# Moving the second attention's value and key products to other stages, and rounding all gate chunks on GpSimd

**Trace summary.** The page is one execution under the profiler, slowest core; times in us unless marked ns, Lnnn a source line. Parts: engine busy times, 40 slices in busy tenths (PEclk is TensorE's granted clock), DMA queues, the critical chain, the costliest instruction groups (busy, mean ns, idle before and its releaser), DMA issues. The chain is left out here.

```text
span 1080.0 us, 20169 instructions
## 1 busy us (share of the span) xinstructions
PE 932.2 (86%) x6641; PEld 827.9 (77%) x6641; DVE 783.9 (73%) x1572; ACT 604.1 (56%) x1047; POOL 303.9 (28%) x460
## 2 busy tenths in 40 slices
PE   5699999999399998502799956999999989999998
PEld 4578888887288776302689946999999977998898
DVE  4458888876478899898798624777777859666671
ACT  4257777776377588698386434666666534222230
POOL 5213333321199087500024121111111114111210
PEclk9889999999699999855799977999999988999999
DMA  6845555541233187687113566656656410001001
GB/s 186 249 122 148 146 146 146 148 128 41 103 132 156 59 272 241 227 276 250 67 68 139 197 162 143 150 124 124 124 124 124 102 40 1 20 21 39 19 19 40
DMA packets 100661, 135.69 MB, mean 126 GB/s; under 512 B 42727, under 2 KB 76519, under 8 KB 98167
## 3 DMA queue, kind: packets, MB, share of 16 engines
q1 hardware_dynamic: 99686, 132.61, 43.9%
q10 hardware_dynamic: 608, 1.18, 0.5%
q0 software_dynamic: 304, 1.10, 0.3%
HBM read 69.73 MB, written 45.82 MB: 107 GB/s over the span
## 5 line engine op out<-in xcount | busy, mean ns | idle before, releaser
L2738 ACT ACTIVATE f_h<-bank,f_b 128x512 f32<-128x512 f32 x64 | 43.4, 690 | 113.1 <-PE bank L43 64.7
L41 PE MATMUL bank<-f_xt_hi,f_w_all 128*128 128x512 f32 x192 | 78.2, 407 | 7.0 <-DMA f_xt_lo<-x_spill 5.0
L746 DVE TENSOR_REDUCE a_maxima<-bank 128x4 f32<-128x308 f32 x128 | 60.3, 471 | 29.7 <-PE bank L812 28.2
L681 ACT ACTIVATE a_prob<-bank 77x512 f32<-77x512 f32 x128 | 72.4, 588 | 13.4 <-PE bank L837 13.0
L43 PE MATMUL bank<-f_xt_hi,f_w_all 128*128 128x512 f32 x192 | 77.2, 402 | 0.0
L42 PE MATMUL bank<-f_xt_lo,f_w_all 128*128 128x512 f32 x192 | 77.1, 401 | 0.0
L834 PE MATMUL bank<-a_stack,a_kb 96*77 96x256 f32 x256 | 72.7, 307 | 0.6 <-ACT a_mt L674 0.5
L43 PE MATMUL bank<-f_w_hi,f_h_lo 128*128 128x256 f32 x256 | 72.6, 283 | 0.0
L42 PE MATMUL bank<-f_w_lo,f_h_hi 128*128 128x256 f32 x256 | 72.5, 283 | 0.0
L41 PE MATMUL bank<-f_w_hi,f_h_hi 128*128 128x256 f32 x256 | 72.0, 281 | 0.0
L1930 POOL TENSOR_SCALAR f_gcode<-f_hid,f_codes 128x768 int16<-128x768 f32 x24 | 58.8, 2460 | 37.3 <-DVE f_codes L1596 24.3
(11 more groups left out here) (319 smaller groups left out, 3145.9 us busy)
## 6 DMA issues: line engine op xcount, KB each, us to landing
u_spill<-f_ubuf SPq DMA_DIRECT2D x48, 256.0 KB, 2.6
f_w_all<-u_spill SPq DMA_DIRECT2D x24, 512.0 KB, 5.3
a_stack<-a_queries SPq DMA_DIRECT2D x16, 512.0 KB, 4.8
a_q_max<-a_q_hi SPq DMA_DIRECT2D x30, 256.0 KB, 4.5
a_kb<-a_key_spill SPq DMA_DIRECT2D x96, 77.0 KB, 2.7
xres<-in_x SPq DMA_DIRECT2D x16, 256.0 KB, 4.2
a_queries<-a_q_hi SPq DMA_DIRECT2D x16, 256.0 KB, 3.4
a_queries<-a_q_lo SPq DMA_DIRECT2D x16, 256.0 KB, 3.7
```

The lines of the kernel that those rows point to most:

```text
L41: nc.tensor.matmul(out, w_hi, m_hi, start=start, stop=False)
L681: act.activation(prob[0:S, n % 4, :, :].rearrange("p a b -> p (a b)"), (S0, S1)[n % 2][0:S, :], ACT.Exp, scale=SCALE).then_inc(probs, 1)
L746: dve.tensor_reduce(maxima[:, t, 4 * k:4 * k + 4], MX[:, 0:4 * SE].rearrange("p (h s) -> p h s", s=SE)[:, :, 0:S], AX.X, ALU.max).then_inc ...
L2738: act.activation(h[:, n % 2, :], hbank[n % 4][:, :], ACT.Gelu, bias=b1[:, n:n + 1]).then_inc(h_ready, 1)
```

**Starting point.**

| what | before |
|---|---|
| median of 3 runs | 1075.92 us |
| profiled execution: its own time | 1081.99 us |
| profiled execution: span | 1080.0 us |
| PE / DVE / ACT / POOL busy in the span | 932.2 / 783.9 / 604.1 / 303.9 us |
| PE busy, 240 to 300 us (end of the first attention) | 42.1 of 60 us |
| PE busy, 460 to 500 us (second rounding in the FFN) | 0.0 of 40 us |
| PE busy, 530 to 630 us (down products, keys, values) | 97.3 of 100 us |

**Computes.**

```
x = x + tanh(g_xattn[0]) * attention0(layernorm(x), ctx)     # 16 heads of 16
x = x + tanh(g_ffn[0])   * quantised_ffn(layernorm(x))       # 256 -> 768 -> 256
x = x + tanh(g_xattn[1]) * attention1(layernorm(x), ctx)     # 8 heads of 64, inner 512
x = x + tanh(g_ffn[1])   * butterfly_ffn(layernorm(x))       # 256 -> 1024 -> 256

# attention1: what the change moves
k = context @ Wk ; v = context @ Wv          # need neither x nor the first block
# quantised_ffn: act_qdq takes its scale from the maximum of the whole tensor
up = act_qdq(x @ qdq(w_up).T) ; gate = act_qdq(x @ qdq(w_gate).T)
sig = fixed_qdq_u16(sigmoid(gate)) ; gate = act_qdq(gate * sig)
out = act_qdq(gate * up) @ qdq(w_down).T
```

**Patch.** The values of the second attention are made in the first attention's lead-in and first slots, by 20 halves of which each is one of the two contraction chunks of one product, and stored to DRAM from staging rows. The context's parts and Wk are copied to a tile of their own (`kept`) in a late slot, and the twelve keys are made in the closing order of the first attention. The quantised down weights are turned before those of gate and up. The FFN's down stage loses both, and the tiles of the second attention are laid out anew, so that the values are fetched there as soon as the last code is made. GpSimd rounds all 32 gate chunks, with two operations instead of one; ScalarE makes every second uint16 conversion instead of every fourth.

```diff
@@ first attention, lead-in
                 load(sp, 2, 0)
+                sp.dma_start(raw[:], late["wqkv"][:, 2 * inner1:3 * inner1]...).then_inc(raw_in, 16)
...
-                sp.wait_ge(kb_stored, 32)
-                for n, w in enumerate(("w_gate", "w_up")):
-                    sp.dma_start(fw[...], ffn[w]...).then_inc(fw_in, 16)
-                sp.dma_start(fw[...], ffn["w_down"]...).then_inc(fw_in, 16)
...
                 for b in range(B):
+                    if b == QUERY_AT[1]:
+                        pe.wait_ge(raw_split, 1)
+                        pe.wait_ge(k_done, len(KJ))
+                        for n in range(DC):
+                            half_value(pe, n)
+        def half_value(pe, n):
+            i, kc = n // DC, n % DC
+            at = v_rows(i)
...
+            last = three_passes(nc, v_bank(i)[0:at.stop - at.start, 0:inner1], c_hi[:, kc, at], c_lo[:, kc, at],
+                                wv_hi[kc], wv_lo[kc], kc == 0, kc == DC - 1)
@@ first attention, orders of the slots
-        PE_EARLY = "xt mx0 mx1 mx2 mx3 mx4 mx5 mx6 q0 mx7 q1 mt".split()
-        ACT_EARLY = "xt xn mt q1".split()
+        PE_EARLY = "xt u2 u3 mx0 u4 mx1 u5 mx2 u6 mx3 u7 mx4 u8 mx5 u9 mx6 q0 mx7 q1 mt".split()
+        ACT_EARLY = "xt e1 e2 xn e3 e4 mt q1".split()
-        SP_SLOT = "xl qw vb k0 qr k1".split()
+        PE_FIRST = "s0 s1 xt u10 mx0 u11 s2 s3 mx1 u12 s4 q0 u13 mx2 p1 s5 mx3 u14 p3 s6 mx4 u15 s7 mx5 u16 t0 q1 u17 mx6 p5 t1 mx7 u18 u19 mt t2 p7".split()
+        ACT_FIRST = "s0 s1 xt s2 e5 s3 p1 s4 e6 s5 p3 e7 s6 q1 e8 s7 xn p5 e9 mt p7".split()
+        PE_LAST = "key0 t3 key1 key2 at0 key3 key4 pr0 pr1 key5 key6 key7 key8 key9 key10 key11".split()
+        ACT_LAST = "key0 st2@14 key1 at0 key2 key3 key4 key5 key6 key7 st2 key8 key9 key10 key11".split()
+        DVE_LAST = "key0 norm key1 as am@14 key2 key3 key4 pu st1 key5 key6 key7 key8 am key9 key10 key11".split()
+        SP_SLOT = "xl qw vb k0 qr k1 keep".split()
+        SP_EARLY = "xl qw vb k0 qr k1 e0 e1 e2 e3 e4 fw0".split()
+        SP_FIRST = "xl qw vb k0 qr k1 e5 e6 e7 e8 e9 fw1 fw2".split()
+        KEEP_AT = {"keep": B - 4, "rk": B - 3, "sk": B - 3}
-            slot(B, 0, pre=False, far=False, ahead=False, front=False, middle=False)
-            slot(B + 1, 1, pre=False, far=False, ahead=False, front=False, middle=False, back=False)
+            for what in closing:
+                name, _, at = what.partition("@")
+                at = int(at or B - 1)
+                step(name, at, at % 2)
@@ first FFN, gate chunks
-            ACT_CODES = list(range(0, NG, 4))
-            ACT_SIGMA = list(range(2, NG, 4))
+            ACT_SIGMA = list(range(1, NG, 2))
-                    pool.tensor_scalar(gcode[:, i % NC, :], gate_part(i), codes[:, SG:SG + 1], None,
-                                       ALU.mult).then_inc(pool_gcoded, 1)
+                    pool.tensor_scalar(gcode[:, i % NC, :], gate_part(i), codes[:, SG:SG + 1], 1.0, ALU.mult,
+                                       ALU.mult).then_inc(gcoded, 1)
@@ first FFN, down products
                 for b in range(B):
                     prod(b)
-                    for n in range(NK):
-                        if KEYS_AT[n] == b:
-                            key_product(n)
-                    for i in range(NV):
-                        if VALUES_AT[i] == b:
-                            value_product(i)
@@ the same, SyncE
+                weight("wq")
+                weight("wo")
+                sp.wait_ge(ocoded, late["values_free"])
+                for half in range(2):
...
+                    sp.dma_start(late["values"][0:S, bs, :, :]..., late["v_dram"][...]...)
-                fetch_values(0, NV)
-                fetch_values(1, NV)
```

More of the change, by code:

```diff
@@ L127, in stacked_attention @@
             "p (b c s) -> p b c s", c=C, s=SE) for n in range(2))
-        values = sb("values", [P, B, HEADS, PITCH])
+        with ExitStack() as room:
+            values = room.enter_context(nc.sbuf_tensor("a0_values", [P, B, HEADS, PITCH], F32))
+        kept = sb("kept", [P, B * HEADS * PITCH], F32R)
+        raw = sb("raw", [P, DC, env["late"]["inner"]])
         kb = sb("kb", [P, 2, 2, PAIRS, SE], F32R)
@@ L223, in stacked_attention @@
         fw = keys_then_fw[:, 0:3 * FW]
+        late, first = env["late"], env["first"]
+        inner1, heads1 = late["inner"], late["heads"]
+        dv1, C1 = inner1 // heads1 + 1, inner1 // P
+        N_CTX = DC * B * S
+        flat_w = [first_ffn.w_all[:, n, :, :, :].rearrange("p a c n -> p (a c n)") for n in range(2)]
+        flat_d = [x[:].rearrange("p f d -> p (f d)") for x in (first_ffn.d_hi, first_ffn.d_lo)]
+        c_hi, c_lo = (x[:, 0:N_CTX].rearrange("p (c n) -> p c n", c=DC) for x in flat_w)
@@ new lines, in stacked_attention @@
+        wv_hi, wv_lo = ([flat_d[n][:, DC * 2 * inner:DC * 2 * inner + inner1], flat_w[n][:, N_CTX:N_CTX + inner1]]
+                        for n in range(2))
+        kept_hi, kept_lo = (kept[:, n * N_CTX:(n + 1) * N_CTX].rearrange("p (c n) -> p c n", c=DC) for n in range(2))
+        wk_hi, wk_lo = (kept[:, 2 * N_CTX + n * DC * inner1:2 * N_CTX + (n + 1) * DC * inner1].rearrange(
+            "p (c n) -> p c n", c=DC) for n in range(2))
+        NV1, NSTAGE = -(-B * S // P), 6
+        KEYS1 = [(c, b0, nb) for b0, nb in ((0, 6), (6, 6), (12, 4)) for c in range(C1)]
@@ new lines, in stacked_attention @@
+        NK1 = len(KEYS1)
+        v_at = keys_then_fw.shape[1] - NSTAGE * heads1 * dv1
+        v_stage = keys_then_fw[:, v_at:].rearrange("p (n h v) -> p n h v", n=NSTAGE, h=heads1)
+        k_stage = [(q_hi[:, n, :, :].rearrange("p c t -> p (c t)"), q_lo[:, n, :, :].rearrange("p c t -> p (c t)"))
+                   for n in range(2)]
+        k_stage.append((xt_hi[:].rearrange("p c t -> p (c t)"), xt_lo[:].rearrange("p c t -> p (c t)")))
+        NKS = len(k_stage)
+        raw_in, raw_rounded, raw_split, ones_made = (sem(x) for x in ("raw_in", "raw_rounded", "raw_split", "ones_made"))
@@ new lines, in stacked_attention, with v_rows, v_bank @@
+        v1_sum, v1_done, c_kept = sem("v1_sum"), sem("v1_done"), sem("c_kept")
+        v1_saved = [sem(f"v1_saved{n}") for n in range(NSTAGE)]
+        k1_sum, k1_rounded, k1_done = sem("k1_sum"), sem("k1_rounded"), sem("k1_done")
+        def v_rows(i):
+            return slice(i * P, min((i + 1) * P, B * S))
+        def v_bank(i):
+            return (T1, PV, O0, O1)[i % 4] if i <= 4 else T1
+        def half_value(pe, n):
+            i, kc = n // DC, n % DC
+            at = v_rows(i)
+            if i in (4, 5):
+                pe.wait_ge(v1_done, 1)
+            elif i > 5:
+                pe.wait_ge(v1_done, i)
+            last = three_passes(nc, v_bank(i)[0:at.stop - at.start, 0:inner1], c_hi[:, kc, at], c_lo[:, kc, at],
+                                wv_hi[kc], wv_lo[kc], kc == 0, kc == DC - 1)
+            if kc == DC - 1:
+                last.then_inc(v1_sum, 1)
@@ new lines, in move_value, with save_value @@
+        def move_value(act, i):
+            at = v_rows(i)
+            rows = slice(0, at.stop - at.start)
+            act.wait_ge(v1_sum, i + 1)
+            if i >= NSTAGE:
+                act.wait_ge(v1_saved[i % NSTAGE], 16)
+            act.activation(v_stage[rows, i % NSTAGE, :, 0:dv1 - 1],
+                           v_bank(i)[rows, 0:inner1].rearrange("p (h v) -> p h v", h=heads1),
+                           ACT.Copy).then_inc(v1_done, 1)
+        def save_value(sp, i):
+            at = v_rows(i)
+            sp.wait_ge(v1_done, i + 1)
+            sp.dma_start(late["v_dram"][at, :],
+                         v_stage[0:at.stop - at.start, i % NSTAGE, :, :].rearrange("p h v -> p (h v)"),
+                         ).then_inc(v1_saved[i % NSTAGE], 16)
@@ L329, in stacked_attention @@
             c_raw = tmp("c_raw", [P, DC, B * S])
[L330 to L333, removed]
+            kv_hi, kv_lo = (x[:, 0:DC * 2 * inner].rearrange("p (c n) -> p c n", c=DC) for x in flat_d)
             bo_raw = tmp("bo_raw", [P, D])
@@ L436, in _ @@
                     round_query(act, "xt", b, b)
+                    if b == 0:
+                        act.wait_ge(raw_in, 16)
+                        for kc in range(DC):
+                            last = act.activation(wv_hi[kc], raw[:, kc, :], ACT.Copy)
+                        last.then_inc(raw_rounded, 1)
+                    else:
+                        act.wait_ge(kb_stored, 32)
+                        act.wait_ge(ones_made, 1)
+                        move_value(act, 0)
                     ln_normalise(act, b + 1)
@@ L470, in _ @@
                         ln_moments(dve, QUERY_AT.index(b) + 1, (QUERY_AT.index(b) + 1) % 2)
+                    if b == 2:
+                        dve.wait_ge(raw_rounded, 1)
+                        for kc in range(DC):
+                            last = dve.tensor_tensor(wv_lo[kc], raw[:, kc, :], wv_hi[kc].bitcast(F32), ALU.subtract)
```

(118 more changed lines are left out.)

274 lines of the change are left out of this document (61 added, 213 removed).

**Outcome.** New time over old: 0.9967, so close to no change.

| what | before | after |
|---|---|---|
| median of 11 runs | 1076.55 us | 1073.28 us |
| lowest and highest | 1074.70, 1080.61 us | 1068.78, 1074.91 us |
| ratio, with its 95% interval | | 0.9967 (0.9951 to 0.9983) |
| profiled execution: its own time and span | 1081.99, 1080.0 us | 1069.92, 1067.9 us |
| PE / DVE / ACT / POOL busy | 932.2 / 783.9 / 604.1 / 303.9 us | 925.7 / 776.4 / 600.6 / 278.8 us |

The change takes off 3.3 us, or 0.3%. The table cuts four traces at the same instructions.

The account below looks back on a forecast made before the run. The prediction took TensorE to bound the down stage, VectorE close behind, and GpSimd to limit the gates unless two operations were quicker. It summed 1075.9 - 20 - 5 + 7 + 4 + 2 to about 1063 us, range 1046 to 1078 us.

Parts of the forecast that it names:

- within 0.5%: Outcome for the whole kernel: time within 0.5% of before, chance 0.15; faster by over 0.5% had 0.72, slower 0.13.
- The down stage gives back 20 us: First FFN's down products: moving value and key matmuls frees an estimated 27 us of TensorE; VectorE close behind, 20 us off.
- The values, fetched earlier, shorten the step behind the down stage by 5 us: Around 645 us: values fetched before the down stage ends, so idle TensorE with a busy queue shortens, 5 us off.
- The lead-in costs 7 us: First attention's start: ten value halves in the TensorE-filled first slot, stores joining a queue already at 0.94; 7 us on.
- the value matmuls around 45 us come at little cost: First attention's lead-in: a third of the value products falls into a half idle, half-clock stretch, at little cost.
- The drain costs 4 us: First attention's end: five of twelve keys fit its waits, seven follow the last projection; 4 us on.
- The hope that the busy TensorE would keep its clock: First attention's drain: TensorE, kept busy by the keys, may also keep its clock; no separate size given.
- GpSimd becomes the limiter of the gates, 2 us on: Gate chunks: GpSimd rounds 32 at 2.46 us, 79 us, limiting unless two operations are quicker; VectorE loses eight conversions.
- roughly 75 us: Gate stage: the time the 32 chunks took before, set against 79 us of GpSimd rounding.
- -14 us for the move: Moved values and keys: 20 off in down stage, 5 off behind it, 7 on in lead-in, 4 on in drain.

**Why the prediction was wrong.**

The forecast was 1063 us, 12.9 us less than before; the kernel took 1073.3 us, 10.3 us more than that, and the change took off 3.3 us of 1076.6 us. The time lies in the range given, but the gain is a quarter of the forecast, and "within 0.5%" had a chance of 0.15 only. **The main cause is in the first attention, which took in the moved work: it grew by 26 us, where the sum had 11 us (7 for the lead-in, 4 for the closing part, the drain). The largest piece that a run takes out is SyncE's wait for the value stores, which held back the load of a later batch's x; with the last value stores and the two weight loads behind them moved after that load, and only that, the kernel took 1064.3 us instead of 1073.3 us.** That this comes within 1.3 us of the forecast is in part luck, since other terms missed on both sides.

Point by point:

- *The down stage gives back 20 us.* Right in mechanism, a little small: 107.8 us became 84.7 us, so 23 us. TensorE was full there with the extra products (97.3 of 100 us), and without them it and VectorE are close to level (77.5 and 70.2 us busy in 85.6 us).
- *The values, fetched earlier, shorten the step behind the down stage by 5 us.* It shortened by 7 us, from 24.9 and 24.0 us (two traces of the old order) to 17.3 and 17.7 us (two of the new). The fetch of 2.5 MB was issued at 628.9 us before and at 613.0 us after, ahead of the last addition at 627.3 us, and TensorE's wait for its key loads fell from 10.0 to 0.7 us.
- *The lead-in costs 7 us: TensorE's value matmuls in the first slot, and more bytes in a busy queue.* This is the step that failed. The time from the start to SyncE's query load (a_stack) for the fifth batch grew by 11.4 us in the traces, from 94.0 to 105.4 us, and most of it had another maker. The prediction priced work and bytes and left out what SyncE waits for. SyncE issues in order: from 71.7 to 80.2 us it issued the value stores and waited for them to land, and it issued the next x at 81.3 us, 12.4 us after its slot's query load instead of 2.5 us. VectorE waited 5.9 us for that x, TensorE 5.8 us for VectorE, and in the slot behind the wait TensorE was granted 0.80 of its clock. Leaving out 40 of the 60 value matmuls did not remove TensorE's wait (6.0 us); issuing the stores and weight loads behind the x load did: that slot went from 20.8 to 14.7 us, and the growth up to the fifth load from 11.4 to 4.0 us. So the work and the bytes alone cost less than the 7 us charged. That the value matmuls around 45 us come at little cost was right: the second a_stack load is issued at 48.7 us after and at 49.9 us before.
- *Nothing was counted for the later slots.* The eleven slots after the fifth load grew from 148.4 to 156.0 us, and stayed so (154.1 to 156.6 us) with the stores later, with fewer value or key passes, and without the keys. Between 120 and 300 us TensorE waits 7.6 us, in nine pieces, for the first attention's key loads, a wait that comes to 0.3 us in the trace of before between 110 and 275 us:

```profile
PE bank L995 <- DMA a_kb<-a_keys: 7.6, 9, 1.6
```

  The last of these slots also holds the copy of 2.5 MB of the context, with 0.5 MB of Wk. It took 16.1 us against 13.7 us before, at a DMA share of 0.90 against 0.48, with the longest of those waits, 1.6 us, in it:

```profile
245.26:261.34 16.08, 14.56 (x133) 11.83 (x131) 10.45 (x27) 9.75 (x21) 1.54 (x6) 1.00 0.90 297
228.69:242.41 13.72, 13.16 (x122) 10.79 (x121) 9.91 (x25) 9.14 (x20) 1.53 (x6) 1.00 0.48 126
```

  It took as long in the traces with the stores later and without the keys (16.2 and 16.0 us). So some 2.4 of the 7.6 us fall in the slot of the copy, which no run took away, so that its part is likely and not shown; why the key loads land later in the other slots is not settled.
- *The drain costs 4 us, since seven keys follow the last projection.* It cost 7.3 us. The place was right and the size was not: with no keys made there, 6.3 us came back, and the kernel took 1065.2 us in one run. TensorE's time alone did not set it: with one pass of three the drain kept 52.3 of 52.8 us, because ScalarE then waits 6.5 us for the stores of the three pairs of key tiles, instead of 2.6 us. The hope that the busy TensorE would keep its clock brought nothing that shows in the next stage: from the FFN's scale to the first product of a gate chunk it is 92.3 us before and 93.3 us after.
- *GpSimd becomes the limiter of the gates, 2 us on, unless the form with two operations is quicker.* It is: 2.2 us at least for one rounding became 0.90 us. The gates gave 3.6 us where 2 us were charged; alone, on the kernel before, they took it from 1077.4 to 1073.9 us. With one operation for all 32 chunks the changed kernel took 1077.8 us and ScalarE waited for GpSimd. The condition was named, and the sum took the wrong side of it, from durations of the old form. The "roughly 75 us" that it set against them measured 73.1 us.
- *The sum.* 1075.9 - 20 - 5 + 7 + 4 + 2 is 1063.9, which was given as 1063; the microsecond changes nothing here.

The account is cleanest against the trace with the new gates alone, since that one lies on its median: +26 (first attention) -23 (down stage) -7 (step behind), and +1 and -1 in the rest, which is -4.2 us for the move; the medians say -0.6 us (1073.9 to 1073.3 us). The profiled execution of after lies 3.4 us below its own median, which is about the difference; single executions of one kernel spread over up to 9 us, so it is not assigned to a stage. The forecast had -14 us for the move. The timed runs say: gates alone 0.9959, whole change 0.9967. Moving values and keys earned nothing until the wait was taken out of SyncE's queue.

**What to carry to other kernels.**

When stores and loads are added to a queue that issues in order, write down what each of them waits for and which load stands behind it; the bytes may be free and the wait not. Work moved into a stage for its idle TensorE has to be priced for all its steps there, the rounding, the staging tiles and the stores too: here cutting the matmuls of the drain's keys by two thirds moved the drain by 0.5 us only, since the stores of the three pairs of tiles came forward as the next limit, and leaving the keys out gave 6.3 us. And a change of two parts should be timed in parts: the small one, the gates, gave 3.6 us, and the whole 3.3 us.

**What the runs showed of the hardware.**

GpSimd multiplied a 128x768 float32 tile by a column and wrote int16 in 2.20 to 3.06 us with one operation, and in 0.90 to 1.55 us with a second multiplication by 1.0 behind it, on the same engine, shapes and types; putting the first form back brought 2.20 to 3.30 us back. 0.903 us over 768 elements is 1.18 ns for each. The Trainium skill, page "GPSIMD Engine Reference", section "4.1 Engine selection", says of GpSimd that work with one tensor input is roughly at line rate; by that rule both forms, which have the same one tensor input, should take about the same time; the one with a single operation took 2.4 times as long as the other, and the measurement decides. Why the shorter form is the slower one, no run here shows.

A TensorE with less to do did not end earlier: with two of three passes of the moved value products left out, the first slot had 101 matmuls instead of 119, TensorE was granted 0.75 of its clock there instead of 1.00, and the slot took 20.3 us instead of 20.2 us.
